# Tail means folded into the centring, a new slot table, and reordered loads in a pipelined GNN and attention kernel

**Profiler page.** One profiled execution on the slowest core, in us unless ns is written; L12 is line 12 of the kernel. 1 busy time (PEld: TensorE's weight loads), 2 busy tenths in 40 slices (PEclk: granted clock), 3 DMA queues, 4 the chain that ended last, 5 costly groups with the idle time before them and its releaser, 6 DMA issues.

```text
span 1170.0 us, 33450 instructions
## 1 busy us (share of the span) xinstructions
PE 1053.2 (90%) x10397; PEld 646.9 (55%) x10464; DVE 907.8 (78%) x2525; ACT 649.3 (55%) x1458; POOL 612.3 (52%) x547
## 2 busy tenths in 40 slices
PE   6689999999999999999999999999999999989632
PEld 3345555565656556565656556565656565555312
DVE  3476676788888888888888888888888888877565
ACT  2236565565666575565666666665656666545310
POOL 3012251655557474756557474746557474738311
PEclk9689999999999999999999999999999999999855
DMA  3343334233243334243243334242342332320000
GB/s 116 85 119 81 113 84 120 70 90 108 79 124 86 105 84 123 62 114 89 79 124 88 103 86 121 68 123 75 79 125 87 104 88 75 85 80 21 5 18 18
DMA packets 81901, 102.45 MB, mean 88 GB/s; under 512 B 11700, under 2 KB 61364, under 8 KB 81844
## 3 DMA queue, kind: packets, MB, share of 16 engines
q1 hardware_dynamic: 81844, 101.72, 31.4%
HBM read 63.41 MB, written 23.07 MB: 74 GB/s over the span
## 4 chain that ended last, share of the span: by engine, by line
PE 59%; DVE 19%; issue 10%; ACT 5%; POOL 4%; DVEq 1%; DMA 1%; SPq 1%; ACTq 0%; POOLq 0%
PE O L735 10%; PE MX L703 7%; PE SH L797 7%; PE ST L720 7%; PE SH L825 5%; PE SH L778 3%; PE ST L723 3%; PE SH L770 3%; PE SH L814 3%; PE SH L742 2%; DVE bst L1085 2%; DVE masked L1075 2%; DVE qlo L1154 2%; PE SH L841 1%; PE SH L868 1%
## 5 line engine op out<-in xcount | busy, mean ns | idle before, releaser
L922 ACT ACTIVATE PT<-ST 128x512 f32<-128x512 f32 (+1 forms) x704 | 362.3, 559 | 99.9 <-PE ST L723 98.3
L1075 DVE CUSTOM_DVE_ANT_0 masked<-MX,maskrow 128x512 bf16<-128x512 f32 (+1 forms) x512 | 308.6, 620 | 62.1 <-PE MX L703 32.6
L571 POOL TENSOR_TENSOR psum<-PT 128x768 f32<-128x768 f32 x128 | 231.3, 1827 | 169.2 <-ACT PT L922 150.4
L703 PE MATMUL MX<-KT,QT 96*128 96x256 f16 (+3 forms) x1024 | 240.1, 304 | 19.0 <-DVE mx L1075 13.1
L720 PE MATMUL ST<-QT,KT 98*128 98x512 f16 (+1 forms) x704 | 234.4, 365 | 6.4 <-DMA QT<-mlo 1.5
L723 PE MATMUL ST<-masknegT,identb 128*128 128x128 bf16 x702 | 171.6, 244 | 0.0
L735 PE MATMUL O<-PT,V 128*32 128x512 f32 (+3 forms) x2048 | 167.5, 439 | 0.9 <-ACT PT L922 0.7
L1080 DVE TENSOR_REDUCE mx<-MX 128x2 f32<-128x512 f32 (+1 forms) x192 | 131.6, 685 | 38.4 <-PE MX L709 31.2
L703 PEld LDWEIGHTS MX<-KT,QT 96*128 96x128 f16 x1024 | 89.1, 99 | 119.3 <-DVE mx L1075 61.0
L638 POOL TENSOR_TENSOR trs<-tvs,mhalf 128x16 f32<-128x16 f32 x30 | 87.3, 2908 | 98.0 <-DVE tvs L1224 98.0
L720 PEld LDWEIGHTS ST<-QT,KT 98*128 98x128 f16 x704 | 69.5, 99 | 95.2 <-ACT PT L922 38.8
(11 more groups left out here) (186 smaller groups left out, 1757.1 us busy)
## 6 DMA issues: line engine op xcount, KB each, us to landing
QT<-q_scratch SPq DMA_DIRECT2D x128, 256.0 KB, 4.1
adj_i<-adj SPq DMA_DIRECT2D x16, 1024.0 KB, 7.7
q_scratch<-qhi SPq DMA_DIRECT2D x64, 128.0 KB
q_scratch<-qlo SPq DMA_DIRECT2D x64, 128.0 KB
mrep<-nonzero_scratch SPq DMA_DIRECT2D x64, 128.0 KB
xin<-x SPq DMA_DIRECT2D x16, 256.0 KB, 4.3
x2ring<-x SPq DMA_DIRECT2D x16, 256.0 KB, 4.3
KT<-khi SPq DMA_DIRECT2D x128, 32.0 KB, 3.2
```

Source lines behind the costliest of these rows:

```text
L571: pool.tensor_tensor(psum[:, e0:e0 + ne], first, second, ALU.add).then_inc(added, 1)
L703: mm = nc.tensor.matmul(MX[:, mx_bank(n, pos), i * w:i * w + w], QT[0:96, n, e0 + i, P * c:P * c + P], KT[0:96, n, 0:w], start=(i == 0), s ...
L922: nc.scalar.activation(PT[:, n % 2, a:a + ne * w], ST[:, (11 * n + c) % 2, 0:ne * w], ACT.Exp, scale=SCALE).then_inc(exp_done, 1)
L1075: nc.vector.tensor_tensor_reduce(out=masked[:, mx_bank(n, pos), 0:w], in0=MX[:, mx_bank(n, pos), 0:w], in1=maskrow[:, S - w:S], scale=1.0, ...
```

**Old kernel.**

| what | value |
|---|---|
| time, median of 3 runs | 1170.78 us (1170.16 to 1172.79) |
| the profiled execution's own time | 1171.85 us |
| its span | 1170.0 us |
| PE busy | 1053.2 us (90%) |
| DVE busy | 907.8 us (78%) |
| ACT busy | 649.3 us (55%) |
| POOL busy | 612.3 us (52%) |

**Reference program.**

```python
# x (16, 512, 128) f32, adj (16, 512, 512) int32
def _layernorm(x, axis=-1, eps=1e-05):
    m = jnp.mean(x, axis=axis, keepdims=True)
    v = jnp.var(x, axis=axis, keepdims=True)
    return (x - m) / jnp.sqrt(v + eps)

# gnn(x, adj): h = x @ W_msg; messages = (adj^T @ h) / degree, 0 where the degree is 0
#              relu(x @ W_upd + messages + bias)
# ffn(x): NH = NE = 4, D = 32
sx = jnp.einsum('bsh,ndh->bnsd', x, hl_w) + hl_b[None, :, None, :]
q = jnp.einsum('bnsd,neod->bneso', sx, wq)
k = jnp.einsum('bnsd,nod->bnso', sx, wk)
v = jnp.einsum('bnsd,nod->bnso', sx, wv)
scores = jnp.einsum('bnesd,bntd->bnest', q, k) * d ** 0.5 + causal
att = jax.nn.softmax(scores, axis=-1)
qkv = jnp.einsum('bnest,bntd->bnesd', att, v)
...                                   # zero where sx == 0; out = qkv laid out by expert
gs = jax.nn.softmax(jnp.einsum('bnsf,nef->bnse', out, gate_w) + gate_b[None, :, None, :], axis=-1)
mixed = jnp.einsum('bnsed,bnse->bnsd', out.reshape(b, nh, s, ne, d), gs)
resid = sx[jnp.arange(nh), jnp.arange(nh)]
hn = layernorm(mixed + resid, ln_g, ln_b)                  # over D = 32, EPS 1e-8: the tail begins
fx = jnp.transpose(hn, (0, 2, 1, 3)).reshape(b, s, nh, d)
hx = jax.nn.relu(jnp.where(fx == 0, 0.0, fx @ fc1_w.T + fc1_b))
hx = jnp.where(fx == 0, 0.0, hx @ fc2_w.T + fc2_b)
fout = layernorm(hx + fx, fnorm_g, fnorm_b).reshape(b, s, h)
fg = jax.nn.softmax(fout @ fgate_w.T, axis=-1)
# ffn returns fout times fg, head by head

x = x + gnn(_layernorm(x, axis=-1), adj, ...)
x = x + ffn(_layernorm(x, axis=-1), ...)
```

**Patch.** The tail's mean is no longer stored: the centring takes the row sum, multiplies it by -1/D and adds y in one scalar_tensor_tensor. The addition of epsilon to the variance in the two layernorms of the preparation goes from VectorE to GpSimd. On SyncE the key loads come ahead of the query loads, and the store of qhi no longer waits for qlo. The slot tables of score tiles, chunks, products with V, shared banks and elementwise steps have other numbers. The semaphore increments that fill VectorE's instruction stream in the first 54 slots of an iteration stand in iterations 1 and 2 in place of 0 and 1.

```diff
@@ -47,52 +47,52 @@
 MX_BANKS = 3
 
 MAX_TILES = [
-    (1, 0, 2), (3, 3, 1), (2, 2, 1), (2, 3, 1), (1, 2, 2), (2, 1, 1), (2, 0, 1), (3, 2, 1), (0, 0, 4), (3, 1, 1),
-    (3, 0, 1),
+    (1, 2, 2), (3, 0, 1), (0, 0, 4), (3, 3, 1), (1, 0, 2), (2, 3, 1), (2, 1, 1), (2, 0, 1), (3, 2, 1), (3, 1, 1),
+    (2, 2, 1),
 ]
-MAX_SLOT = [1, 1, 3, 4, 5, 8, 8, 11, 12, 13, 15]
+MAX_SLOT = [1, 1, 5, 7, 8, 9, 9, 11, 12, 12, 14]
 TILES = len(MAX_TILES)
 FILLERS = {("xnT", 0): 9, ("hu0", 0): 2, ("msg0", 1): 3, ("xn2T", 2): 30, ("sxT", 2): 2, ("q", 2): 2}
 
 CHUNKS = [(0, e, 1) for e in range(4)] + [(1, e, 1) for e in range(4)] + [(2, 0, 2), (2, 2, 2), (3, 0, 4)]
-CHUNK_SLOT = [1, 1, 2, 2, 4, 4, 8, 8, 12, 14, 15]
+CHUNK_SLOT = [1, 1, 2, 4, 5, 7, 7, 8, 10, 10, 12]
 PT_OFF = [0, 2048, 3584, 4608]
 PT_W = 5120
 LAST_CHUNK = [3, 7, 9, 10]
 
-AV_SLOT = [10, 16, 16, 16]
+AV_SLOT = [10, 15, 15, 16]
 
 
 REST = (2, 3)
-ADD_SLOT, ADD_PARTS = 13, 2
+ADD_SLOT, ADD_PARTS = 14, 2
 
 
 USES = [
-    ("mT", 0, 1, 0), ("nat0", 0, 2, 1), ("nat1", 0, 5, 0), ("q", 0, 8, 1), ("L", 0, 9, 0), ("LT", 0, 11, 0),
-    ("xnT", 0, 11, 1), ("hu0", 0, 12, 0), ("hu1", 0, 13, 1), ("L", 1, 0, 1), ("q", 1, 1, 0), ("msg0", 1, 2, 1),
-    ("msg1", 1, 3, 0), ("nat0", 1, 3, 1), ("fxT", 1, 4, 1), ("nat1", 1, 5, 0), ("mT", 1, 7, 1), ("fxT_b", 1, 7, 0),
-    ("h1T", 1, 13, 0), ("LT", 1, 15, 1), ("h1T_b", 1, 15, 1), ("xn2T", 2, 0, 1), ("h2", 2, 1, 1), ("sxT", 2, 2, 0),
-    ("q", 2, 5, 0), ("L", 2, 7, 1), ("mT", 2, 9, 0), ("nat0", 2, 9, 1), ("LT", 2, 11, 1), ("kT", 2, 12, 0),
-    ("nat1", 2, 14, 1), ("h2_b", 2, 14, 1), ("L", 3, 0, 1), ("mT", 3, 1, 1), ("foT", 3, 5, 1), ("q", 3, 5, 0),
-    ("fg", 3, 6, 1), ("foT_b", 3, 6, 0), ("nat0", 3, 8, 0), ("LT", 3, 10, 1), ("fg_b", 3, 12, 1), ("v", 3, 14, 0),
-    ("sxn", 3, 15, 0), ("nat1", 3, 15, 1),
+    ("nat0", 0, 3, 0), ("q", 0, 4, 1), ("mT", 0, 5, 0), ("nat1", 0, 8, 0), ("L", 0, 9, 1), ("xnT", 0, 11, 1),
+    ("LT", 0, 11, 0), ("hu0", 0, 13, 0), ("hu1", 0, 14, 1), ("q", 1, 2, 1), ("L", 1, 2, 0), ("msg0", 1, 2, 1),
+    ("msg1", 1, 3, 0), ("nat0", 1, 4, 1), ("mT", 1, 5, 0), ("nat1", 1, 7, 1), ("fxT", 1, 8, 0), ("LT", 1, 11, 1),
+    ("fxT_b", 1, 11, 1), ("h1T", 1, 13, 1), ("h1T_b", 1, 15, 0), ("xn2T", 2, 0, 0), ("h2", 2, 1, 0),
+    ("sxT", 2, 2, 1), ("q", 2, 6, 0), ("L", 2, 7, 1), ("mT", 2, 9, 1), ("h2_b", 2, 10, 0), ("LT", 2, 11, 0),
+    ("nat0", 2, 13, 1), ("kT", 2, 14, 0), ("nat1", 2, 14, 1), ("mT", 3, 0, 0), ("L", 3, 1, 1), ("q", 3, 2, 0),
+    ("foT", 3, 3, 1), ("foT_b", 3, 4, 1), ("fg", 3, 6, 1), ("v", 3, 7, 0), ("fg_b", 3, 7, 1), ("LT", 3, 11, 1),
+    ("nat0", 3, 11, 0), ("nat1", 3, 12, 0), ("sxn", 3, 14, 0),
 ]
 
 PLACE_AT = (0, 3)
-V_SLOT, OM_SLOT = 2, 0
+V_SLOT, OM_SLOT = 7, 0
 
 VECTOR_AT = {
-    "stats": (0, 2), "upd0": (0, 13), "upd1": (0, 13), "agg0": (1, 2), "agg1": (1, 3), "x2": (1, 4),
-    "stats2": (1, 5), "nz": (3, 1), "gate": (2, 15), "gate2": (3, 3), "y": (0, 4), "xc": (0, 11), "var": (0, 14),
-    "xs": (1, 1), "nzf": (1, 8), "y2": (2, 1), "mean2": (2, 3), "xc2": (2, 7), "var2": (2, 8), "xs2": (2, 15),
-    "head": (3, 7), "head2": (3, 9), "out": (3, 12),
+    "stats": (0, 1), "upd0": (0, 14), "upd1": (1, 0), "agg0": (1, 2), "agg1": (1, 2), "x2": (1, 2), "stats2": (1, 7),
+    "nz": (3, 4), "gate": (3, 0), "gate2": (3, 3), "y": (0, 8), "xc": (0, 9), "var": (0, 11), "xs": (1, 0),
+    "nzf": (1, 11), "y2": (2, 4), "mean2": (2, 4), "xc2": (2, 4), "var2": (2, 11), "xs2": (2, 15), "head": (3, 6),
+    "head2": (3, 8), "out": (3, 11),
 }
 SCALAR_AT = {
-    "xn": (0, 8), "xn2": (1, 12), "adj": (0, 11), "lex": (3, 0), "sq": (0, 15), "sq2": (2, 9), "fex": (3, 6),
+    "xn": (0, 9), "xn2": (1, 11), "adj": (0, 12), "lex": (3, 3), "sq": (0, 11), "sq2": (2, 8), "fex": (3, 8),
 }
 POOL_AT = {
-    "rs": (0, 8), "rs2": (1, 5), "mix0": (3, 2), "mix1": (3, 5), "mix2": (3, 7), "mix3": (3, 15), "trs": (0, 13),
-    "g": (1, 1), "fx": (1, 4), "h1m": (2, 4), "trs2": (2, 13), "g2": (2, 14), "fo": (3, 0), "fmul": (3, 6),
+    "rs": (0, 5), "rs2": (1, 10), "mix0": (3, 5), "mix1": (3, 9), "mix2": (3, 10), "mix3": (3, 12), "trs": (0, 14),
+    "g": (1, 3), "fx": (1, 6), "h1m": (2, 10), "trs2": (2, 14), "g2": (2, 14), "fo": (2, 14), "fmul": (3, 7),
 }
 BANK = {(name, k): bank for name, k, _, bank in USES}
 
@@ -213,14 +213,14 @@
         self.y, self.xc, self.xs = groups("ty"), groups("txc"), groups("txs")
         self.fx, self.fo, self.mul = groups("fx"), groups("fo"), groups("fmul")
         self.g, self.w, self.u = self.y, self.sq, self.xs
-        self.sum, self.mean, self.vs, self.rs = small("tsum"), small("tmean"), small("tvs"), small("trs")
+        self.sum, self.vs, self.rs = small("tsum"), small("tvs"), small("trs")
         self.fxT, self.nzf, self.h1r, self.h1m, self.out = [
             tile(f"{name}_{first}", S) for name in ("fxT", "nzf", "h1r", "h1m", "outb")]
         self.foT = self.fxT
         self.fsub, self.fex, self.fgs = [small(name).rearrange("p (c n) -> p c n", n=NH) for name in ("fsub", "fex", "fgs")]
         self.fmax, self.fsum, self.frec = [tile(f"{name}_{first}", C) for name in ("fmax", "fsum", "frec")]
-        self.dve = Steps(sem(f"tail_vector_{first}"), ("y", "sum", "mean", "xc", "vs", "xs", "nzf", "u", "w", "y2", "sum2",
-                                                       "mean2", "xc2", "vs2", "xs2", "fmax", "fsub", "fsum", "frec", "fgs",
+        self.dve = Steps(sem(f"tail_vector_{first}"), ("y", "sum", "xc", "vs", "xs", "nzf", "u", "w", "y2", "sum2",
+                                                       "xc2", "vs2", "xs2", "fmax", "fsub", "fsum", "frec", "fgs",
                                                        "out"), first)
         self.act = Steps(sem(f"tail_scalar_{first}"), ("sq", "sq2", "fex"), first)
         self.pool = Steps(sem(f"tail_pool_{first}"), ("rs", "g", "fx", "h1m", "rs2", "g2", "fo", "fmul"), first)
@@ -311,6 +311,7 @@
         rs = sb("rs", [P, C])
         shift = sb("shift", [P, C])
         minus = sb("minus", [P, C])
+        eps = sb("eps", [P, C])
         xn = sb("xn", [P, C, H])
         xnT = sb("xnT", [P, S])
         hS = sb("hS", [P, C, 132])
@@ -414,10 +415,10 @@
         om_done = sem("outputs_masked")
         qhi_done = sem("q_high")
         khi_done = sem("k_high")
-        g_dve = Steps(sem("prep_vector"), ("stats", "aggr", "var", "deg0", "rec0", "gs0", "agg0", "deg1", "rec1",
-                                           "gs1", "agg1", "x2", "stats2", "aggr2", "var2", "nz"))
+        g_dve = Steps(sem("prep_vector"), ("stats", "aggr", "deg0", "rec0", "gs0", "agg0", "deg1", "rec1",
+                                           "gs1", "agg1", "x2", "stats2", "aggr2", "nz"))
         g_act = Steps(sem("prep_scalar"), ("xn", "adj", "h0", "h1", "xn2"))
-        g_pool = Steps(sem("prep_pool"), ("rs", "scaled", "shift", "rs2", "scaled2", "shift2"))
+        g_pool = Steps(sem("prep_pool"), ("var", "rs", "scaled", "shift", "var2", "rs2", "scaled2", "shift2"))
         x_dve = Steps(sem("mix_vector"), ("zr", "lg", "lgb", "lmax", "lsub", "lsum", "lrec", "lw", "lw2"))
         x_act = Steps(sem("mix_scalar"), ("lex",))
         x_pool = Steps(sem("mix_pool"), tuple(f"{w}{n}" for n in range(NH) for w in ("prod", "half", "mixed")))
@@ -465,8 +466,8 @@
                 for k in range(4):
 
                     if ph.att if k < 3 else ph.prep:
+                        load_keys(*ahead(v, k, 1))
                         load_query(*ahead(v, k, 1))
-                        load_keys(*ahead(v, k, 1))
                     if ph.att:
 
                         ready(nz_out, (v + 1) * 16)
@@ -483,11 +484,13 @@
                     if ph.query(k):
                         b, n = ahead(v, k, LOOK)
                         bank, c = use_count(ph, v, "q", k)
-                        ready(sh_free[bank], c + 1)
+                        ready(qhi_done, b * 4 + n + 1)
 
                         ready(q_in[(n + 2) % NH], (b + 1 if n >= 2 else b) * 32)
 
                         for r, part in enumerate((qhi, qlo)):
+                            if r:
+                                ready(sh_free[bank], c + 1)
                             sp.dma_start(q_dram[n % 2, r].rearrange("d e s -> e d s"), part[:]).then_inc(q_out, 16)
                     if k == 1 and ph.prep:
                         ready(g_dve.sem, g_dve.after(v + 1, "x2"))
@@ -600,6 +603,7 @@
 
             pool.memset(mhalf[:], -0.5)
             pool.memset(minus[:], -1.0)
+            pool.memset(eps[:], EPS_GNN)
             for t in (ident, identb, maskneg):
                 pool.memset(t[:], 0.0)
             pool.memset(masknegT[:], 0.0)
@@ -638,6 +642,8 @@
                 pool.tensor_tensor(dst, src, mhalf[:, 0:src.shape[-1]], ALU.pow).then_inc(steps.sem, 1)
 
             def norm_scale(b, two):
+                pool.tensor_tensor(ve[:], mv[:, :, 1], eps[:], ALU.add).then_inc(g_pool.sem, 1)
+                pool.wait_ge(g_pool.sem, g_pool.after(b, "var" + two))
                 power(g_pool, rs[:], ve[:])
```

(14 more changed lines are left out.)

**Forecast.** TensorE was taken to hold the steady part; 1170.8 - 2.6 (VectorE work) - 0.2 (ending) - 1 (new slots) = 1167.0 us, 8 times in 10 within 1157 to 1177.

**After the run.** The edit hardly moved the run time (+0.35%).

| kernel | median | range | runs |
|---|---|---|---|
| before | 1171.12 us | 1170.12 to 1172.99 | 8 |
| after | 1175.26 us | 1172.78 to 1177.73 | 8 |

The ratio is 1.0035, 95% interval 1.0026 to 1.0045: slower by 0.35%, about 4.1 us. The profiled execution of after took 1172.78 us, the fastest of its eight, so its span of 1170.7 us shows less than the whole loss.

What follows compares the result with a forecast made beforehand.

Steps and rivals of the forecast that it cites:

- TensorE holds the steady part: Steady batches: TensorE bounds the pipeline at 63.5 us a batch, idle some 2.1 us; no matmul is removed.
- A fifth of the VectorE time that is removed reaches the end: Tail batches: of about 0.9 us removed from VectorE per batch, 0.2 us a batch or 2.6 us is gained.
- GpSimd gains two small additions and has slack: Each batch: GpSimd takes over two small epsilon additions and has slack for them.
- The epsilon addition was priced at 0.187 us: Layernorms of each batch: each of two epsilon additions leaving VectorE counts 0.187 us.
- The new slots take 1 us more off: Slot tables: the new slots decide the rest, taken as 1 us more gain.
- The ending, a net 0.2 us of gain: Ending: four means leave VectorE's chain, about 0.9 us; the gate behind the second scaling gives back about 0.7 us.
- Loads and stores free no wait of size: DMA order: qhi before qlo and keys before queries free little; TensorE waited for a DMA 1.5 us.
- The strongest way to slower: VectorE bunching for some 4 us, plus gate exponential, costs TensorE 0.6 us a batch: 1176 us; slower by over 0.2%: 0.28.

**Why the prediction was wrong.**

**The outcome.** A gain of about 4 us was forecast, and the kernel became 4.1 us slower (1171.12 to 1175.26 us, ratio 1.0035). The main cause is the new slot tables. The old code with the new tables alone is slower by 0.59% (1179.71 us against 1172.15), and the new code with the old tables is level with before (1171.83 against 1172.15 us, ratio 0.9998, interval 0.9989 to 1.0006). Where the time lies is read from one profile of each kernel:

| kernel | start of the loop, us (clock from 30 to 80 us) | one iteration, us | ending, us |
|---|---|---|---|
| before | 252.2 (0.69) | 65.55 | 73.8 |
| new code, old tables | 251.3 (0.69) | 65.81 | 71.7 |
| old code, new tables | 253.8 (0.69) | 65.83, two of them 67.4 | 76.4 |
| after, its fastest execution | 250.3 (0.80) | 65.75 | 74.5 |
| after with one step moved, two kernels | 252.6 and 253.0 (0.73) | 65.81 and 65.83 | 74.5 |

The ending runs from the last masking of the outputs to the end. Against before, the change loses 2.2 us in eleven loop iterations and 0.7 us in the ending. The early start of the loop in the profile of after came with a higher clock there, and the two kernels at 0.73 start 0.4 to 0.8 us later than before. The longer iteration comes with the code edits alone as well as with the tables alone. What the tables add to the new code lies outside the loop: 2.8 us in the ending and, going by the two kernels at 0.73, 1.3 to 1.7 us ahead of the loop. The mean clock of an execution goes with its time too: at 0.965 or 0.966 over the whole run the kernel after took 1172.8 to 1173.1 us, at 0.956 it took 1177.2 to 1177.7 us, and the kernel before at 0.956 took 1172.2 to 1173.3 us. Only the fastest execution of after has a profile, so whether the slower ones lose time elsewhere is not known.

**TensorE holds the steady part, with about 2 us of gaps an iteration: right.** Over ten loop iterations of after with only the idle increments moved back, a kernel with the same loop and no matmul record missing, TensorE was busy 638.4 of 657.6 us, so 1.9 us an iteration were idle. Before and after show 2.18 and 2.43 us, but with 39 and 60 of 6502 matmul records missing, so these are upper bounds and their difference says nothing. The length of an iteration was wrong: 63.5 us came from averaging the light first iterations, that have no tail, with the loop. The loop's own spacing is 65.55 us.

**A fifth of the VectorE time that is removed reaches the end, 0.2 us an iteration or 2.6 us: this step failed.** All code edits together, with the old tables, gained 0.3 us, with an interval from 1.3 us of gain to 0.7 us of loss, and they made the loop's iteration 0.26 us longer (65.81 us). When one step of VectorE was made 1.46 us shorter in every iteration by moving it two slots, the iteration grew by 0.08 us, to 65.83. TensorE's gap reappears at the next semaphore: with the old tables its waits in the loop for VectorE's score banks fell from 6.2 to 0.2 us, while waits of 6.1 and 5.4 us for two steps of ScalarE, absent before, came up. In after they fell only to 5.3 us, while waits of 4.8 us for ScalarE's normalised x, 2.7 us for GpSimd's sums and 3.8 us for its product h1m came up.

**GpSimd gains two small additions and has slack: wrong where it counts.** GpSimd is idle over a third of the loop, but its addition of epsilon stands in front of the power on which the normalised x waits. With the old tables the normalised x began 0.24 us later after the same step of GpSimd, TensorE then waited 0.61 us for the ScalarE step behind it, and the iteration was 0.26 us longer. The sizes agree, but the old tables with the addition left on VectorE were not run, so this cause is read from the trace and not shown by a run.

**The epsilon addition was priced at 0.187 us: mis-sized.** With the new tables VectorE's addition on four columns starts beside a long addition of GpSimd and takes 1.74 us, frees a bank late, and leaves TensorE a gap of 1.2 us. Moved to GpSimd, as the change does, it costs 0.36 us there and the gap is gone: with it back on VectorE the kernel took 1179.05 us, 6.9 us above its own before where after is 4.1 us above. Most of that is not the gap, since an iteration without a clock drop took 65.83 us against 65.75, but the drop of the granted clock that followed it in three iterations at 1.6 us each. So the price of an instruction was right only for where it stood. The same collision made nzf 1.88 us rather than 0.42 us in the loop. The Trainium skill, GPSIMD Engine Reference, section Specifications, says that GpSimd shares its SBUF interfaces with VectorE and contends with VectorE instructions in a two-port mode or with two SBUF inputs. The trace agrees in that such instructions are held up, with 1.74 against 0.17 us and 1.88 against 0.42 us; it does not show in which mode they ran.

**The new slots take 1 us more off: failed, and it decided the sign.** It had no row behind it. With the old code they cost 7.6 us (1179.71 less 1172.15), with the new code 3.4 us in the medians (1175.26 less 1171.83, in different comparisons) and 4.5 us when each is set against its own before. Part of the 7.6 us is the held-up epsilon addition, which the new code avoids. Half of the tables alone cost far more, 1260.53 us with the attention tables put back and 1389.36 us with the side tables put back. In the second, GpSimd's sums come behind a power that waits up to 10.7 us for VectorE; the first was not taken apart. So at least this split cannot be made. Which entries cost the time stays open, and of two entries tried, the VectorE steps nz and nzf, neither brought it down.

**The ending, a net 0.2 us of gain: both terms too small.** From the last masking of the outputs to the end it took 73.8 us before, 71.7 us with the code edits alone, 76.4 us with the tables alone and 74.5 us after. So the code edits, the removed means among them, take 1.9 to 2.1 us off where 0.9 us was said, and the tables, the later gate among them, add 2.6 to 2.8 us where 0.7 us was said. The mechanism of the second is in the trace: with the new tables one more power of GpSimd, 2.92 us at 1102.7 us, stands on the chain that ended last, with the gate behind it. The directions were right. The clock from 1080 to 1170 us was 0.63 and 0.64 with the old code and 0.67 with the new, so a part of the code edits' gain can be clock.

**Loads and stores free no wait of size.** They were not tried by themselves. Nothing contradicts it: with the code edits alone TensorE still waited 1.5 us in all for a DMA, as before.

**The strongest way to slower, bunching on VectorE with the exponential of the gate in the slot in which VectorE wants it, for 1176 us.** The direction came true, but not by this mechanism, and the near hit of the time is luck; its sum is also loose, as 0.6 us in 13 batches on top of 1167 us makes 1174.8 us. VectorE took the first step of the gate's second half without a gap behind the step before it, so it did not wait for the exponential. With the bunch at the gate broken up, by moving the step nz of 0.43 us three slots earlier, the wait behind it stayed (0.61 us an iteration, 0.53 in after) and the kernel took 1175.69 us. The bunch at the second residual was not moved; in an iteration of after it took 2.1 us, from 460.8 to 462.9 us, and the profile lists no wait of TensorE from 459 to 477 us.

**What to carry to other kernels.**

In a pipeline of fixed queues that keeps one engine 97% busy, busy time taken from another engine is worth nothing until a run shows it: 1.46 us off VectorE in each iteration gave back none of it. Ask instead which chain the next matmul waits for, and do not put a moved instruction on it. Slot tables belong together, and mixing halves of two working ones cost 8% and 19%. Judge them by the spacing of one step in the loop, and by the filling and the ending as well, where most of what these tables cost the new code was lost. A short instruction of VectorE that meets a long one of GpSimd can take ten times as long; that was worth a move where a matmul waited behind it with a gap of 1.2 us, and nothing where the gap was 0.38 us. Average an iteration only over turns that do the same work.

**What was not expected of the hardware.**

A tensor_scalar on 128x4 took 0.17 us alone and up to 1.81 us beside a 1.8 us addition on GpSimd; one on 128x512 took 0.42 and 1.88 us. With a gap of 1.2 us on TensorE at a fixed place in each iteration, the granted clock stood at 0.50 for 3.3 us right behind it, but only in some iterations; each time the iteration took 67.4 us rather than 65.8. This holds for both kernels with that gap, with drops in two and in three loop iterations. With gaps of at most 0.53 us the profile of after shows no such drop inside the loop. That the gap brings the drop is read from their places, and was not tried by itself.
